# One matmul in five of an expert MLP's first layer reads 64 partitions instead of 128

## The chip, the cores and the metric

One core of a Trainium2 chip runs the whole program. The metric is the device time of one execution in microseconds, and what is compared is the median over several runs.

## The reference, cut to what matters

The program is one layer of a transformer over 4 sequences of 549 tokens (37 from an image, 512 from text) with 192 features: tokenizer, attention with 12 heads and a second attention to 64 memory rows, then a mixture of 8 experts of which each token takes two. The change lies in the experts' first product, `toks @ w1e`:

```
logits = x @ router_w.T                    # x: normalised h, [N, 192]
weights, sel = top_k(softmax(logits), 2)
toks = x[token_idx]                        # one row per (token, choice)
def mlp(w1e, w2e):                         # w1e [192, 768], w2e [768, 192]
    return gelu(toks @ w1e) @ w2e
ys = vmap(mlp)(w1, w2)                     # 8 experts
out[token] += gate * ys[expert of the choice]
```

## The kernel before, in words

The program has two parts on TensorE. In the first, up to about 480 us, it makes tokens, queries, keys and values, attention (lines 779 to 815: scores into the PSUM tensor `psS`, values into `psO`), the output projection and the router, from an order written out by `plan()`. TensorE, VectorE, ScalarE and GpSimd follow that order, and three PSUM banks (`rings`) pass between them. A bit of this part serves below as a source of durations: the router (lines 837 to 841) multiplies with `wr_a` over 128 partitions and then with `wr_b` over 64; transposes of the last token tile of a sequence read 37 partitions.

In the second part tokens are sorted by expert into 42 slot tiles of 128 rows (`SLOT_TILES`). For each slot tile GpSimd gathers 128 rows of the normalised tokens from HBM into `mx_in` (line 489), and TensorE does, in the order of its loop (lines 917 to 924):

- `slot_T(i + 2)`: two transposes of `mx_in` into `rings` (lines 868 and 872). VectorE splits them into a high part `xh` and a low part `xl`, both in the type F32R that TensorE multiplies in one pass.
- `down(i)`: 12 matmuls (line 904) of the hidden layer with `w2` into `psO`, 6 over 384 columns and 6 over 192.
- `hidden_T(i + 1)`: six transposes of the hidden layer `hg` (line 890).
- `up(i + 2)`: the first product, in two halves of 384 columns (`W`), each a group of five matmuls that accumulate in one PSUM bank (`group`, whose matmul is line 682).

The 192 features are 128 + 64. Features 0 to 127 take three of the five matmuls (high times high, low times high, high times low, from `w1a_high` and `w1a_low`). Features 128 to 191 take two. For these, `w1b` holds the high part of the 64 weight rows in partitions 0 to 63 and the low part in partitions 64 to 127 (line 478), and the token rows are stored twice in HBM (lines 443 and 444: columns 128 to 191, then the same 64 again), so that `xh[:, cur, P:2 * P]` and `xl[:, cur, P:2 * P]` have the 64 features in both halves of the partitions. One matmul over 128 partitions is then x times high plus x times low. `DL` is 64.

ScalarE applies gelu to `psS` (line 646) and rounds the transposed hidden layer (line 652), VectorE takes the difference (line 1205) and sums the results (lines 1212, 1214), ScalarE scales by the gate into `yb` (line 658), and GpSimd adds the 128 rows of `yb` to the output in HBM with an indirect DMA (line 510). Before each of these it waits until the one before has landed (line 509).

Of the kernel before, what the change touches and what calls it, by code (L numbers as in the profile page):

```python
# [38 lines left out]
P = 128  # L39
B = 4  # L40
D = 192
DL = D - P
# [154 lines left out]
def build(nc, a, out):  # L197
# [3 lines left out]
    with ctx:  # L201
# [12 lines left out]
        xh = ctx.enter_context(top("xh", [P, 2, 2 * P], F32R))  # L214
        xl = ctx.enter_context(top("xl", [P, 2, 2 * P], F32R))
# [89 lines left out]
        w1b = sb("w1b", [P, NE * DFF], F32R)  # L305
# [373 lines left out]
        def _(pe):  # L679
            def group(dst, pairs, **kw):  # L680
                for n, (l, r) in enumerate(pairs):
                    ins = pe.matmul(dst, l, r, start=(n == 0), stop=(n == len(pairs) - 1), **kw)  # L682
                return ins
# [190 lines left out]
            def up(i, cur, e):  # L874


                pe.wait_ge(s_mxT, i + 1)
                for half in range(2):
                    cols = bass.ds(e * DFF + half * W, W)
                    ins = group(psS[:, cur, half, 0:W],  # L880
                                [(xh[:, cur, 0:P], w1a[0][:, cols]), (xl[:, cur, 0:P], w1a[0][:, cols]),
                                 (xh[:, cur, 0:P], w1a[1][:, cols]),
                                 (xh[:, cur, P:2 * P], w1b[:, cols]), (xl[:, cur, P:2 * P], w1b[:, cols])])
                ins.then_inc(s_h, 1)

            def hidden_T(i, cur):
# [23 lines left out]
            for c in range(2):  # L910
                drained(pe, ("rank", c))
            slot_T(0, 0, 0)
            up(0, 0, load_expert(0))
            slot_T(1, 1, 0)
            hidden_T(0, 0)
            up(1, 1, load_expert(1))
            with pe.Fori(0, SLOT_TILES // 2 - 1) as pair:
                for u in range(2):
                    i = 2 * pair + u
                    e, e2 = load_expert(i), load_expert(i + 2)  # L920
                    slot_T(i + 2, u, pair + 1, True)
                    down(i, u, e)
                    hidden_T(i + 1, 1 - u)
                    up(i + 2, u, e2)
# [372 lines left out]
```

## Time and profile before

| | |
|---|---|
| median of 3 runs | 746.56 us (743.99 to 752.92) |
| the profiled execution's own time | 743.99 us |
| its span, first to last instruction | 741.9 us |
| mean granted TensorE clock | 0.875 |
| TensorE matmul busy, weight loads busy | 608.7 us (82%), 424.8 us (57%) |
| VectorE, ScalarE, GpSimd busy | 460.0, 353.3, 162.3 us |

PE is TensorE's matmuls, PEld its weight loads, which lie beside the matmuls. A PE record's end is modelled, so what counts below is the distance from one start to the next. 2.4 GHz is a granted clock of 1.0, and 1.2 GHz one of 0.5. In the rows `128*64` is rows by columns of the stationary operand, and so the first number is the partitions that a matmul contracts over.

### The profile page before, as it was taken

How to read it: one execution, taken by the hardware profiler on the slowest of the kernel's cores; microseconds unless marked ns; L12 is line 12 of the kernel's file. 1: busy time of each engine (PE TensorE's matmuls, PEld its weight loads, DVE VectorE, ACT ScalarE, POOL GpSimd, SP SyncE). 2: the span in 40 equal slices, each digit the busy share in tenths (PEclk: the TensorE clock that was granted, in tenths of full speed). 3: DMA queues.
4: the chain of work that ended last, by engine and by line, in shares of the span. 5: the costliest groups of instructions: out<-in, count | busy, mean ns of one | idle time of the engine just before them, and what ended most of it. 6: DMA issues, size and time to landing. Idle time of an engine off the chain costs nothing.

```text
span 741.9 us, 14665 instructions
## 1 busy us (share of the span) xinstructions
PE 608.7 (82%) x5165; PEld 424.8 (57%) x5166; DVE 460.0 (62%) x1026; ACT 353.3 (48%) x664; POOL 162.3 (22%) x116
## 2 busy tenths in 40 slices
PE   3868999899989899899899986400579999999993
PEld 1532454445555555455455544300469999999992
DVE  2459665667578756688567534589735555555551
ACT  3430265566645655565546783522024444444441
POOL 3000000000000000000001133455035556555652
PEclk9785698999989999999689998655579999999997
DMA  7056002500048010250121116532013333333222
GB/s 223 1 146 84 1 2 101 132 2 2 2 132 99 7 50 1 81 131 23 53 89 46 44 53 146 162 97 75 0 36 51 57 53 49 51 56 53 49 42 22
DMA packets 35163, 46.48 MB, mean 63 GB/s; under 512 B 7860, under 2 KB 29861, under 8 KB 35114
## 3 DMA queue, kind: packets, MB, share of 16 engines
q1 hardware_dynamic: 26720, 35.10, 18.7%
q0 software_dynamic: 8064, 9.64, 8.0%
q10 hardware_dynamic: 330, 1.07, 0.4%
q8 instruction: 33, 0.54, 0.3%
q14 instruction: 16, 0.13, 0.1%
HBM read 31.26 MB, written 14.19 MB: 61 GB/s over the span
## 4 chain that ended last, share of the span: by engine, by line
PE 59%; DVE 17%; ACT 7%; DMA 7%; issue 4%; SPq 3%; POOL 1%; DVEq 0%; ACTq 0%; POOLq 0%
PE rings L682 9%; PE psS L682 9%; PE psO L904 8%; PE psO L807 8%; PE psS L792 8%; PE rings L763 7%; DVE mx L1039 4%; PE rings L890 3%; DMA out<-yb,row 3%; SPq L426 2%; DMA stage<-in_w 2%; ACT pr L605 1%; PE rings L822 1%; ACT mrow L596 1%; DVE mt L1041 1%
## 5 line engine op out<-in xcount | busy, mean ns | idle before, releaser
L605 ACT ACTIVATE pr<-psS 128x732 f32<-128x732 f32 x180 | 138.9, 780 | 92.0 <-PE psS L792 91.6
L1039 DVE TENSOR_REDUCE mx<-rings 128x1 f32<-128x512 f32 x192 | 127.5, 687 | 77.3 <-PE rings L763 74.4
L763 PE MATMUL rings<-kst,qst 96*128 96x512 bf16 (+1 forms) x480 | 111.1, 336 | 10.7 <-DMA kst<-parts_transposed 6.2
L807 PE MATMUL psO<-pr,val 128*32 128x183 f32 x1440 | 98.2, 346 | 9.8 <-ACT oT L613 5.0
L480 POOL TENSOR_TENSOR w1a_low<-stage,w1a_high 128x1536 fp32r<-128x1536 f32 x4 | 13.8, 3442 | 421.8 <-ACT w1a_high L639 421.8
L792 PE MATMUL psS<-qst,kst 100*128 100x183 bf16 x720 | 91.7, 256 | 2.2 <-DMA qst<-mrow 2.2
L792 PEld LDWEIGHTS psS<-qst,kst 100*128 100x128 bf16 x720 | 53.1, 101 | 54.5 <-issue 40.0
L904 PE MATMUL psO<-w,hTh 128*128 x252 | 81.0, 370 | 1.3 <-DVE hTl L1205 1.3
L510 POOL DMA_INDIRECT out<-yb,row x42 | 66.4, 1582 | 69.6 <-ACT yb L658 56.2
L652 ACT ACTIVATE hTh<-rings 128x384 fp32r<-128x384 f32 x84 | 36.6, 489 | 76.0 <-PE rings L890 76.0
L763 PEld LDWEIGHTS rings<-kst,qst 96*128 96x128 bf16 (+1 forms) x480 | 38.4, 104 | 42.4 <-DVE mx L1039 13.7
L646 ACT ACTIVATE hg<-psS 128x768 f32<-128x768 f32 x42 | 34.2, 814 | 56.4 <-PE psS L682 56.4
L807 PEld LDWEIGHTS psO<-pr,val 128*32 128x32 f32 x1440 | 29.3, 111 | 54.7 <-issue 34.0
L904 PE MATMUL psO<-w,hTl 128*128 x252 | 57.5, 255 | 0.0
L1205 DVE TENSOR_TENSOR hTl<-rings,hTh 128x384 fp32r<-128x384 f32 x84 | 42.9, 553 | 18.3 <-ACT hTh L652 18.3
L489 POOL DMA_INDIRECT mx_in<-normalised,row x42 | 41.6, 989 | 44.6 <-DVEq L1191 24.1
L904 PEld LDWEIGHTS psO<-w,hTh 128*128 128x128 f32 x252 | 47.5, 188 | 1.5 <-issue 1.5
L904 PEld LDWEIGHTS psO<-w,hTl 128*128 128x128 f32 x252 | 47.5, 191 | 0.0
L855 PE MATMUL psO<-sel,hot 128*128 128x126 f32 x40 | 9.5, 422 | 34.9 <-DVEq L1183 34.9
L1212 DVE COPY ysum<-psO 128x192 f32<-128x192 f32 x42 | 15.0, 358 | 35.6 <-PE psO L904 35.6
L1041 DVE TENSOR_REDUCE mt<-rings 128x8 f32<-128x512 f32 x48 | 32.9, 685 | 6.5 <-PE rings L763 5.4
L1197 DVE CAST xh<-rings 128x256 fp32r<-128x256 f32 x42 | 17.8, 425 | 29.2 <-PE rings L872 29.2
(170 smaller groups left out, 1119.4 us busy)
## 6 DMA issues: line engine op xcount, KB each, us to landing
stage<-in_w SPq DMA_DIRECT2D x10, 768.0 KB, 4.2
parts_transposed<-partsT SPq DMA_DIRECT2D x4, 1440.0 KB, 5.1
kst<-parts_transposed SPq DMA_DIRECT2D x72, 80.0 KB, 3.2
qst<-parts_transposed SPq DMA_DIRECT2D x72, 68.6 KB, 3.0
stage<-in_w SPq DMA_DIRECT2D x8, 384.0 KB, 5.7
rows<-in_txt SPq DMA_DIRECT2D x4, 384.0 KB, 7.5
out<-rows SPq DMA_DIRECT2D x16, 96.0 KB
normalised<-rows SPq DMA_DIRECT2D x16, 96.0 KB
```

The costliest lines, as they stand in the source:

```text
L489: pool.indirect_dma_start(out=mx_in[:, i % 2, :], out_offset=None, in_=xrow, in_offset=bass.IndirectOffsetOnAxis(ap=row[:, i:i + 1], axis= ...
L510: pool.indirect_dma_start(out=out, out_offset=bass.IndirectOffsetOnAxis(ap=row[:, i:i + 1], axis=0), in_=yb[:, i % 2, :], in_offset=None, ...
L605: act.activation(pr[:, n % 3], psS[:, n % 2, :, 0:2 * QC], ACT.Exp, scale=HD ** -0.5).then_inc(s_exp, 1)
L652: act.activation(hTh[:, cur, half * W:(half + 1) * W], ring[1 + half][:, 0:W], ACT.Copy).then_inc(s_hThi, 1)
L682: ins = pe.matmul(dst, l, r, start=(n == 0), stop=(n == len(pairs) - 1), **kw)
L763: ins = pe.matmul(bank(s + (0,))[r:r + n, c:c + k1 - k0], qst[sl][0:KQ, h, t * P:t * P + n], kst[sl][0:KQ, h, k0:k1], start=True, stop=True)
L792: ins = pe.matmul(psS[:, n % 2, j // 2, (j % 2) * QC:(j % 2 + 1) * QC], kst[sl][0:KM, h, k * P:(k + 1) * P], qst[sl][0:KM, h, c * QC:(c + ...
L807: ins = pe.matmul(psO[32 * j:32 * j + VW, 0:QC], val[sl][:, k, h, :], rhs, start=(k == 0), stop=(k == TT - 1))
L904: ins = pe.matmul(*x, start=(c == 0 and x is wide), stop=(c == FC - 1 and x is wide))
L1039: ins = dve.tensor_reduce(mx[0:n, g % 2, t, j:j + 1], bank(s + (0,))[0:n, :], AX, ALU.max)
L1041: ins = dve.tensor_reduce(mt[0:n, g % 2, t], bank(s + (0,))[0:n, :].rearrange("p (j l k) -> p j l k", j=GH, l=2), AX, ALU.max)
L1205: dve.tensor_tensor(hTl[:, cur, cols], ring[1 + half][:, 0:W], hTh[:, cur, cols], ALU.subtract).then_inc(s_hT, 1)
```

## The change

In `up`, the last matmul of each group, low part of the last 64 features times `w1b`, takes partitions 0 to 63 of both operands instead of all 128. It therefore no longer adds the product of the low part of the tokens and the low part of the weights of these features. The other four matmuls of the group keep 128 partitions. No instruction is added, removed or moved.

```diff
@@ -880,7 +880,7 @@
                     ins = group(psS[:, cur, half, 0:W],
                                 [(xh[:, cur, 0:P], w1a[0][:, cols]), (xl[:, cur, 0:P], w1a[0][:, cols]),
                                  (xh[:, cur, 0:P], w1a[1][:, cols]),
-                                 (xh[:, cur, P:2 * P], w1b[:, cols]), (xl[:, cur, P:2 * P], w1b[:, cols])])
+                                 (xh[:, cur, P:2 * P], w1b[:, cols]), (xl[0:DL, cur, P:2 * P], w1b[0:DL, cols])])
                 ins.then_inc(s_h, 1)
```

## Rows read from the trace of the kernel before

**Rows 1.** The page: granted clock in 40 slices, and the chain by line.

```profile
PEclk9785698999989999999689998655579999999997
...
PE rings L682 9%; PE psS L682 9%; PE psO L904 8%; PE psO L807 8%; PE psS L792 8%; PE rings L763 7%; DVE mx L1039 4%; PE rings L890 3%; DMA out<-yb,row 3%; SPq L426 2%; DMA stage<-in_w 2%; ACT pr L605 1%; PE rings L822 1%; ACT mrow L596 1%; DVE mt L1041 1%
```

**Rows 2.** Stretch 560 to 720: length, busy of each engine, PEclk, DMA share, GB/s.

```profile
560.00:720.00 160.00, 160.00 (x1103) 158.26 (x1102) 94.90 (x222) 74.26 (x148) 93.22 (x73) 1.00 0.32 52
```

**Rows 3.** The chain through one slot tile: start us, us, what.

```profile
603.11 1.72 PE psO L904 x12
604.83 0.66 PE rings L890 x6
605.49 1.76 PE psS L682 x10
607.25 0.11 PE rings L868
607.36 0.11 PE rings L872
```

**Rows 4.** Timeline, PE then PEld, around the matmul that changes: start us, us, what.

```profile
606.03 0.34 PE L682 MATMUL psS<-w1b,xl 128*128 x1
606.21 0.34 PE L682 MATMUL psS<-w1a_high,xh 128*128 x1
...
605.86 0.19 PEld L682 LDWEIGHTS psS<-w1b,xl 128*128 128x128 f32 x1
```

**Rows 5.** Timeline, PE then PEld: 128-partition matmuls, 37-partition transposes, 128 again.

```profile
207.34 0.49 PE L792 MATMUL psS<-qst,kst 100*128 100x183 bf16 x4
207.77 0.24 PE L714 MATMUL rings<-identb,qk_parts 37*128 37x37 bf16 x3
207.94 0.39 PE L763 MATMUL rings<-kst,qst 96*128 96x512 bf16 x1
...
207.76 0.14 PEld L714 LDWEIGHTS rings<-identb,qk_parts 37*128 37x128 bf16 x3 [0.15 <-issue]
```

**Rows 6.** Timeline, PEld, the router's matmuls over 64 partitions and what follows.

```profile
263.32 0.29 PEld L682 LDWEIGHTS rings<-wr_b,xT_b 64*128 64x128 f32 x2
263.64 0.16 PEld L807 LDWEIGHTS psO<-pr,val 128*32 128x32 f32 x8
```

**Rows 7.** Timeline, PE then PEld, first 128*128 loads after a 128*64 stage.

```profile
98.09 0.91 PE L682 MATMUL rings<-wqkv_a,xT_a 128*128 128x384 f32 x2
98.84 0.49 PE L682 MATMUL rings<-wqkv_b,xT_b 65*128 65x384 f32 x1
...
98.20 0.19 PEld L682 LDWEIGHTS rings<-wqkv_a,xT_a 128*128 128x128 f32 x1
98.52 0.19 PEld L682 LDWEIGHTS rings<-wqkv_b,xT_b 65*128 65x128 f32 x1
```

**Rows 8.** Timeline, PE: three transposes after a switch, and six in the slot loop.

```profile
222.27 0.55 PE L822 MATMUL rings<-cst,oT 128*128 128x128 f32 x3
...
604.67 0.82 PE L890 MATMUL rings<-cst,hg 128*128 128x128 f32 x6
```

**Rows 9.** Timeline, POOL then ACT, the end: scatters of tiles 38, 39, 41.

```profile
721.33 1.57 POOL L510 DMA_INDIRECT out<-yb,row  x1 [2.76 <-DMA out<-yb,row]
725.62 1.55 POOL L510 DMA_INDIRECT out<-yb,row  x1 [2.71 <-DMA out<-yb,row]
...
734.26 1.55 POOL L510 DMA_INDIRECT out<-yb,row  x1 [2.79 <-DMA out<-yb,row]
...
724.00 0.46 ACT L658 ACTIVATE yb<-ysum,gate_of 128x192 f32<-128x192 f32 x1
...
728.14 0.46 ACT L658 ACTIVATE yb<-ysum,gate_of 128x192 f32<-128x192 f32 x1
```

**Rows 10.** Timeline, PE, first slot tile at a granted clock of 0.5.

```profile
544.91 0.52 PE L682 MATMUL psS<-w1a_low,xh 128*128 x1
545.23 0.52 PE L682 MATMUL psS<-w1b,xh 128*128 x1
```

## The prediction

> **What bounds the kernel now.** I read the page first, for the chain by line [rows 1]: it is TensorE in most places, the three lines of the slot loop (904, 890 and the psS share of 682) among them, and only in the loop does the change have instructions. The busy time of each engine in a stretch of that loop comes next [rows 2]: in 160 us TensorE's matmuls are busy 160 us and its weight loads 158.26, VectorE 94.90, ScalarE 74.26, GpSimd 93.22, at a granted clock of 1.0 (2.4 GHz) throughout. So TensorE has no hole there, and each nanosecond that it gains or loses in a tile is the kernel's. The chain through one tile says how its 4.36 us are made up [rows 3]: 1.72 for the 12 matmuls of `down`, 0.66 for six transposes, 1.76 for the ten matmuls of `up`, 0.11 for each of two transposes. The third view is the timeline around the edited matmul [rows 4]. It starts at 606.03 and the next at 606.21, 0.176 us per matmul by the sum of ten (1.76 / 10). At 2.4 GHz its 384 columns need 0.160 us. Its own weights were loaded from 605.86 on, while the matmul before it was running: in this row of equal matmuls a load is hidden.
>
> **The matmul itself: nothing.** The 384 columns still stream past, 0.160 us, and the load is still 128 columns wide. The loads of the 64-partition router matmul show it [rows 6]: two of them take 0.29 us together, that is 0.19 for one and 0.10 to 0.11 between their starts, which is what a 128-partition load takes (0.19 each, [rows 7]). A load of 64 partitions is not quicker, and it was hidden anyway. No instruction goes, so the gain side of the sum is 0.
>
> **The change of height: a stop before it.** What the row of before doesn't have in `up` is a neighbour of another height, but elsewhere the trace does. Four score matmuls over 100 partitions start at 207.34, three transposes over 37 partitions follow at 207.77, a matmul over 96 at 207.94 [rows 5]. A score matmul has 183 columns, 0.076 us at 2.4 GHz. Four of them with a first one some 0.01 longer end their streaming at 207.34 + 0.01 + 4 x 0.076 = 207.66, or 207.67 with rounding. The next load starts at 207.76, and its row has 0.15 us idle before it with no semaphore named ("issue"). So from the end of streaming to the first load of the other height it takes 0.10 us, where in the slot loop a load starts while the matmul before is still streaming [rows 4]. The way back costs the same: the three transposes stream 37 columns each (0.015 us), their starts are 0.025 to 0.04 apart, and the 96-partition matmul starts 0.17 after the first of them, some 0.09 later than a fourth transpose would have. The router, which is the edited shape (64*128 beside 128), has the same stop [rows 6]: two loads of 0.11 each and 0.32 from the first to the next load of another shape leave 0.10. I take 0.097 us from the end of streaming. In the edited group the matmul before would have held the engine 0.176 with a streaming of 0.160, so the stop adds 0.097 - 0.016 = 0.081 us to the distance between starts. If the 0.016 is not slack that the stop can use, it adds 0.097. Those are the two ends, 0.08 and 0.10.
>
> **And the load behind it, in the open.** After the stop the first load isn't hidden any more, since it starts only then. Its price [rows 7]: the first matmul with `wqkv_a` after a stage of another shape starts with its load at 98.09, the second load comes at 98.20, the second matmul at 98.52 (there the load of the next begins), the third at 98.84. So the first takes 0.43 and the second 0.32, though they are equal: the 0.11 of a 128-column load is laid open. For a transpose the same is cheaper [rows 8]: three after a switch take 0.55, where six in a row take 0.82, that is 0.27 + 5 x 0.11, so three should take 0.49; 0.055 is laid open. Below, this part could cost nothing if the load ran ahead of the stop; above, 0.11.
>
> **The sum.** Each group has its short matmul last, so each has two changes of height, four in a tile. Into the short one (two per tile): 0.081 + 0.105 = 0.186. Out of it to `w1a_high`, `xh` of the second half (one): 0.186. Out of it to the transposes of `slot_T` (one): 0.081 + 0.055 = 0.136, say 0.14. A tile costs 3 x 0.186 + 0.14 = **0.70 us** more, 5.06 instead of 4.36. By the ends it is between 4 x 0.08 = 0.32 (no load laid open) and 4 x 0.21 = 0.82.
>
> The Trainium skill (TensorEngine Tiling, Key Properties) says that "changing tiling mode (not just tile) drains the TensorE", and lists 64 rows as a mode of its own. [...]
>
> **How often, and what hides it.** There are 42 tiles. In the first, TensorE still has the clock at 0.5 (matmuls 0.32 apart [rows 10]), where I expect the stops to cost up to twice as much; this and the short waits for gathers around it I leave against each other. In the loop nothing hides the loss, since TensorE has no hole [rows 2], and whoever waits for it (gelu, the rounding, `yb`, the scatters) only waits longer. The end is different [rows 9]. The last scatters are 4.30 us apart, each waiting for the landing of the one before, which is nearly the period of a tile, and the one of tile 39 goes out at 725.62 though its `yb` was ready at 724.00 + 0.46 = 724.46. With 5.06 us per tile this queue of 1.16 us dissolves. The end then follows from `yb` of tile 39: + 0.3 to the issue, tile 40's `yb` 4.14 + 0.70 later (728.14 + 0.46 - 724.46, plus the edited `up(41)` between), then its scatter, and 4.30 more: 9.45 us instead of 734.26 - 724.46 = 9.80. So 41 tiles count in full, the last one's loss is covered, and 0.35 comes back: 41 x 0.70 - 0.35 = **28.4 us**. The profiled execution of 743.99 becomes 772.4. The median shown is 2.57 above the profiled one, so the forecast for it is 746.56 + 28.4 = **775.0 us**, 3.8% slower.
>
> **Rivals.** (a) The load is hidden, only the stop is paid. For it: loads that run under the matmul before [rows 4]. Against it: the load is laid open after each switch [rows 7, 8]. Cost 4 x 0.08 x 41 = 13 us, time 760. The Trainium skill (TensorE: Matmul & The Clock Gate, The mechanism) has a rule on this side, that loads are pulled ahead of matmuls in flight where row groups don't conflict or the background weight buffer is the target; by it the time would be this rival's. I give it 0.10.
>
> (b) No stop at all, not slower: a 64-partition matmul that starts at partition 0 is run as a 128-partition one with the lower half idle, or the F32R kind is treated otherwise than the F32 and bf16 of the switches in the trace [rows 5 to 8]. It decides if the load of `w1b,xl` still starts together with the matmul before. Then nothing changes, 746.6, and with the scatters just as close as before no second effect follows. For it only that no F32R switch stands in the trace; against it that the 37 and 64 partitions there [rows 5, 6] start at partition 0 too. 0.07.
>
> (c) The stop is longer for this kind, or the 0.016 can't be used: 4 x 0.206 x 41 = 34 us, 780. It is inside the range; the load records in the slot loop are the same 0.19 us [rows 4] as in the router's switch [rows 6]. 0.15.
>
> (d) The granted clock. TensorE would be without streaming or load for some 0.4 us of each 5.06. If the clock fell to 0.5, matmuls would be 0.32 apart [rows 10] and not 0.176, 1.8 times as far; the loop is 41 x 4.36 = 179 us, so a tenth of it at that level adds some 14 us to the 28, and half of it some 70. Against it: the slices of the attention part, with a change of shape at each score and value stage, hold 0.9 or more in most places [rows 1]. 0.05, over 785.
>
> **How the numbers follow.** The forecast as summed, 768 to 779, has 0.60; (c) 0.15, (a) 0.10, (b) 0.07, (d) 0.05, and 0.03 for something faster than before, for which I see no mechanism. The range is 765 to 783: it takes in (c), leaves out (a), (b), (d), and widens the likeliest case by the 4 us by which the runs of before differ from their median either way. A measurement of this kernel can tell about 2% from no change, which is 15 us: faster 0.02, within 2% 0.13 (most of (a), all of (b)), slower 0.85.
>
> **What would show it.** In the changed kernel the load of `w1b,xl` starts about 0.26 us after the start of the matmul before it and no longer together with it, the matmul after it comes 0.28 to 0.29 behind that load, the period between two `slot_T` is about 5.06 us, the PEld row has some 0.2 us without work four times a tile, and the last scatters no longer wait for a landing except the very last. The stretches before 540 us are unchanged. I would be wrong if the loads stay under the matmul before (b), if the next matmul comes 0.176 after the load (a), or if the clock in the loop isn't 1.0 (d).

## The result: 3.7% slower

| | before | changed |
|---|---|---|
| median | 747.84 us (4 runs) | 776.97 us (4 runs) |
| lowest run | 743.99 us | 772.41 us |
| profiled execution, its time | 743.99 us | 772.41 us |
| its span | 741.9 us | 770.6 us |

Ratio 1.0365, 95% interval 1.0267 to 1.0465. It compares the faster executions of both kernels, without the one of 787.25 us and three more of the changed kernel at 794 to 795 us, and so isn't the quotient of the medians, 1.039. A second series on another occasion gave 1.0348 (1.0252 to 1.0444), which is no verdict by itself. The forecast was 775.0 us for the median and 772.4 for the profiled execution.

The time of one and the same kernel varies by up to 3%: in one series the kernel before took 746.38 us at a mean granted clock of 0.882 and 768.65 at 0.835. So below each verdict on the loop rests on its period (the time from one slot tile to the next), read from the trace, and the ratio stands beside it.

First the page of the changed kernel: its granted clock in 40 slices and its busy times.

```profile
PE 638.3 (83%) x5165; PEld 419.5 (54%) x5166; DVE 460.0 (60%) x1026; ACT 353.4 (46%) x664; POOL 162.5 (21%) x116
...
PEclk9785698999999899998799986555899999999998
```

VectorE has 460.0 us of work as before, ScalarE 353.4 for 353.3. TensorE "works" 30 us more with the same 5165 matmuls, though no matmul has more to do: its records run through the stops shown below, so busy time alone would mislead here. Weight loads went from 424.8 to 419.5.

Where the time went is seen in stretches. The first two rows are of the kernel before, the others of the changed one (length, busy of each engine, granted clock, DMA).

```profile
0.00:541.00 541.00, 422.37 (x3906) 242.24 (x3908) 351.33 (x774) 268.04 (x496) 56.43 (x34) 0.84 0.27 68
541.00:720.00 179.00, 176.98 (x1198) 173.78 (x1198) 103.16 (x240) 80.66 (x159) 99.63 (x78) 0.99 0.31 51
```

```profile
0.00:541.00 541.00, 421.89 (x3905) 241.89 (x3906) 351.47 (x774) 268.19 (x496) 56.45 (x34) 0.84 0.28 68
541.00:749.00 208.00, 206.34 (x1200) 169.15 (x1200) 103.52 (x240) 80.75 (x159) 100.15 (x79) 0.99 0.26 44
```

Up to 541 us the two executions are alike, with the same granted clock. Then the same stretch of matmuls, 1198 records before and 1200 now, takes 208 us and not 179. The weight loads fill 169 of 208 us where they filled 174 of 179: that is the hole in a row that was full. The chain through one slot tile, against [rows 3]:

```profile
599.78 2.34 PE psS L682 x10
602.12 0.26 PE rings L868
602.37 0.11 PE rings L872
602.48 1.72 PE psO L904 x12
604.20 0.66 PE rings L890 x6
604.86 0.17 PE psS L682
```

From one `up` to the next it is 604.86 - 599.78 = 5.08 us, where it was 4.36. The ten matmuls went from 1.76 to 2.34 and the first transpose behind them from 0.11 to 0.26; `down` and the six transposes are the same. And the timeline of that `up`, PE and then PEld, against [rows 4]:

```profile
600.14 0.34 PE L682 MATMUL psS<-w1b,xh 128*128 x1
600.41 0.44 PE L682 MATMUL psS<-w1b,xl 64*128 x1
600.78 0.44 PE L682 MATMUL psS<-w1a_high,xh 128*128 x1
601.06 0.34 PE L682 MATMUL psS<-w1a_high,xl 128*128 x1
...
600.41 0.18 PEld L682 LDWEIGHTS psS<-w1b,xl 64*128 64x128 f32 x1 [0.25 <-issue]
600.78 0.19 PEld L682 LDWEIGHTS psS<-w1a_high,xh 128*128 128x128 f32 x1 [0.18 <-issue]
```

The load of `w1b,xl`, 64 partitions now, starts at 600.41, with its own matmul and 0.27 us after the matmul before it, where it used to start together with that one. 0.25 us of idle weight path stand before it, with no semaphore named. The next load comes 0.37 us later, again after a hole of 0.18, and the matmul that it belongs to holds the engine 0.28. Three distances of 0.27, 0.37 and 0.28 stand where there were three of 0.175 (to the nanosecond 0.268, 0.366 and 0.279, the median over the tiles).

The end answers to [rows 9]. POOL's scatters, then the rows of `yb`:

```profile
753.70 1.55 POOL L510 DMA_INDIRECT out<-yb,row  x1 [3.51 <-ACT yb L658]
758.61 1.55 POOL L510 DMA_INDIRECT out<-yb,row  x1 [3.35 <-ACT yb L658]
762.91 1.55 POOL L510 DMA_INDIRECT out<-yb,row  x1 [2.75 <-DMA out<-yb,row]
...
752.97 0.46 ACT L658 ACTIVATE yb<-ysum,gate_of 128x192 f32<-128x192 f32 x1
```

The scatter of tile 39 (753.70) follows its `yb` (ready 753.43) at once, tile 40's waits for `yb` too, and only the last one waits for a landing.

### The profile page after: what moved, and what is told of

Its sections match the earlier page's. It is cut to its first block, busy times and chain, and to the rows that moved or that the text cites. A ratio compares the mean times of both kernels' runs of the same rounds, so it can differ in the third digit from the quotient of the medians.

```text
span 770.6 us, 14665 instructions
## 1 busy us (share of the span) xinstructions
PE 638.3 (83%) x5165; PEld 419.5 (54%) x5166; DVE 460.0 (60%) x1026; ACT 353.4 (46%) x664; POOL 162.5 (21%) x116
## 4 chain that ended last, share of the span: by engine, by line
PE 63%; DVE 17%; ACT 7%; DMA 5%; issue 4%; SPq 3%; POOL 1%; DVEq 0%; ACTq 0%; POOLq 0%
PE psS L682 13%; PE rings L682 9%; PE psO L904 9%; PE psO L807 8%; PE psS L792 8%; PE rings L763 7%; DVE mx L1039 4%; PE rings L890 4%; SPq L426 2%; DMA stage<-in_w 2%; PE rings L868 1%; ACT pr L605 1%; PE rings L822 1%; ACT mrow L596 1%; DVE mt L1041 1%
## 5 line engine op out<-in xcount | busy, mean ns | idle before, releaser
L682 PE MATMUL psS<-w1a_high,xh 128*128 x84 | 36.7, 437 | 1.1 <-DVE xl L1199 1.1
L682 PE MATMUL psS<-w1b,xl 64*128 x84 | 36.9, 439 | 0.0
```

## Experiments

Four questions: is it the height (64 against 128 partitions) or just fewer partitions; is the price per change of height or per short matmul; is the load really laid open; and how long is the stop itself.

### 96 partitions

```diff
-(xl[0:DL, cur, P:2 * P], w1b[0:DL, cols])
+(xl[0:3 * DL // 2, cur, P:2 * P], w1b[0:3 * DL // 2, cols])
```

> The last matmul of each group reads 96 partitions instead of 64 (leaves out the product of the low part of the tokens with the low part of the weights for half of the last 64 features). Theory 1, the cost is a stop at each change between a matmul of 64 and one of over 64 partitions, plus the weight load laid open behind it: 96 partitions are treated as 128 (the trace of before has 96, 100 and 65 partitions beside 128 without a stop), so the period between two slot tiles is 4.36 us, that of the kernel before, and the time is within 2 us of before, ratio 1.00. Rival 2, any matmul with fewer partitions than its neighbours costs extra: period about 5.08 us and ratio about 1.037, as in the changed kernel, or something between.

Measured: 0.9957 (0.991 to 1.0003). The chain through a tile:

```profile
601.09 1.73 PE psO L904 x12
...
603.47 1.76 PE psS L682 x10
...
605.45 0.57 PE psO L904 x4
```

605.45 - 601.09 = 4.36 us, the period of before to the hundredth. Fewer partitions as such cost nothing (and win nothing); 64 do.

### The short matmuls side by side

```diff
-                    ins = group(psS[:, cur, half, 0:W], pairs)
+                    ins = group(psS[:, cur, half, 0:W], pairs if half == 0 else pairs[4:] + pairs[:4])
```

(`pairs` is the changed kernel's list, the short matmul last.)

> The changed kernel with the 64-partition matmul last in the first half and first in the second half, so that the two stand side by side in a tile: still two short matmuls per tile, but two changes of height in place of four. Theory 1, the price is per change: from the changed kernel's trace the first half's two changes cost 0.39 us and the second half's 0.33; left are one into the pair (0.20) and one out of `w1b,xh` ... that is, into the pair 0.20 and from the pair back to 128 partitions 0.19, so the period is about 4.36 + 0.39 = 4.75 us and the time about 16 us over before, ratio 1.02. The load of the second short matmul is hidden again, start to start 0.176 us. Rival 3, the price is per short matmul: period stays at 5.08 us, ratio 1.037.

Measured: period 4.73 us (701.06 to 705.79 in the chain), as theory 1 said; still two short matmuls per tile, so a price per short matmul is out.

```profile
701.06 2.14 PE psS L682 x10
...
705.79 0.35 PE psS L682 x2
```

Its timeline, PE and then PEld, shows the pair:

```profile
701.43 0.34 PE L682 MATMUL psS<-w1b,xh 128*128 x1
701.70 0.61 PE L682 MATMUL psS<-w1b,xl 64*128 x2
702.24 0.44 PE L682 MATMUL psS<-w1a_high,xh 128*128 x1
...
701.69 0.29 PEld L682 LDWEIGHTS psS<-w1b,xl 64*128 64x128 f32 x2 [0.25 <-issue]
702.24 0.19 PEld L682 LDWEIGHTS psS<-w1a_high,xh 128*128 128x128 f32 x1 [0.25 <-issue]
```

Two loads in 0.29 us behind one hole: the second starts 0.11 after the first, while the first matmul runs, and is hidden. Only my start to start of 0.176 for the pair was wrong, since the first one's open load lies in that distance: the three distances from 701.43 to 702.24 make 0.81 us, 0.81 - 3 x 0.175 = 0.285. To the nanosecond (median over the tiles) they are 0.268, 0.279 and 0.264: a stop of 0.093 on the way in, the short load in the open for 0.104, and a stop of 0.089 on the way out.

The executions were 1.0335 (1.0246 to 1.0424) of before, some 9 us more than the loop explains (25 by the ratio, 16 by the loop). In the profiled one the clock had been lower ahead of the loop (mean granted clock 0.81 up to 559 us, where the kernel before has 0.84 up to 541):

```profile
0.00:559.00 559.00, 443.26 (x3905) 253.31 (x3906) 354.08 (x774) 269.04 (x496) 56.50 (x34) 0.81 0.26 66
```

These are the same 3905 matmuls, none of them edited, 18 us longer. So the kernel ran once more, beside the changed one on the same chip.

> The kernel with the two short matmuls side by side once more. Its loop period was 4.73 us as theory 1 said, but its executions were 23 us over before and not 16: in the profiled one TensorE's granted clock was 0.5 for 209 us before the loop instead of 172, which lies ahead of every changed instruction. If that is chance from execution to execution, this run gives a ratio nearer 1.02 (763 to 768 us beside 750) and the loop again 4.73 us. If the order in the loop has a cost outside it, the ratio stays at 1.03.

Measured: 1.0273 (1.0185 to 1.0361), lowest execution 766.47 us, period 4.73 us again. The interval takes in both 1.02 and 1.03. I read it as chance in the clock ahead of the loop: in this series the kernel before, too, ranged from 746.38 to 768.65 us, and in the profiled execution the clock was at 0.5 for 239 us ahead of the loop, which began at 565.0 us, against 209 us and 559.6 the first time. The changed kernel run again, below, shows the same (202 us and 554.1, after 172 us and 541.1). But the executions don't exclude a small effect of its own.

> The changed kernel once more, on the same chip as the kernel with two changes of height, for the difference between them: the loops differ by 41 x 0.35 = 14 us. Period 5.08 us, ratio to before 1.035 to 1.04. If the price were per short matmul, both kernels would have the same time.

Measured: 1.0348 (1.0252 to 1.0444), period 5.08 us. The executions of before spread so far in this series that neither ratio is a verdict by itself, and the two intervals overlap. What separates the two kernels is the period, 5.08 us against 4.73.

### A second short matmul per group

```diff
-(xh[:, cur, P:2 * P], w1b[:, cols]), (xl[0:DL, ...
+(xh[0:DL, cur, P:2 * P], w1b[0:DL, cols]), (xl[0:DL, ...
```

> The changed kernel with also the matmul before the short one at 64 partitions (high part of the tokens times the high weights; it leaves out both products with the low weights of the last 64 features): four short matmuls per tile, four changes of height. Theory 1, the price is per change: period 5.08 us as in the changed kernel, ratio to before about 1.037. Rival 3, the price is per short matmul: the extra 0.72 us doubles, period 5.8 us, ratio about 1.077.

Measured: ratio 1.0473 (1.0391 to 1.0555), lowest execution 771.13 us. The profiled one has the same period as the changed kernel:

```profile
600.77 0.26 PE rings L868
...
603.51 2.33 PE psS L682 x10
605.85 0.26 PE rings L868
```

605.85 - 600.77 = 5.08 us, with four short matmuls per tile in place of two. The price is per change of height. The interval of the ratio lies above the expected 1.037 though the period is equal. The executions ranged from 771 to 796 us, and the lowest, 771.13, is beside the changed kernel's 772.41, so I go by the loop; what lengthened the others stays open.

### The change in the second half alone

```diff
+                    k = P if half == 0 else DL
-(xl[0:DL, cur, P:2 * P], w1b[0:DL, cols])
+(xl[0:k, cur, P:2 * P], w1b[0:k, cols])
```

> The change in the second half of each group pair alone, the first half as before: one short matmul and two changes of height per tile, the way out leading to the two transposes of the next slot tile. Theory 1 from the changed kernel's trace: into it 0.093 stop beyond 0.175, then 0.19, and 0.055 laid open at the transposes, 0.34 in all, period 4.70 us, time about 13 us over before. If a change out to a transpose cost as much as one to a matmul, 0.39: period 4.75 us. Rival 3 (per short matmul) says half of 0.72, 4.72 us, and is not told apart by this run.

```profile
700.51 1.96 PE psS L682 x10
702.47 0.26 PE rings L868
...
705.22 0.88 PE psS L682 x5
```

Period 4.70 us (4.71 by these rows), 0.34 over before; the first half then costs 0.72 - 0.34 = 0.38. The way out to a transpose is 0.05 cheaper than to a matmul. (Ratio of two executions 1.0289, 1.0213 to 1.0364, again with a low clock ahead of the loop.)

### A narrower load

(In short: the group is written out here as single calls, and `-` is the call with the changed kernel's operands.)

```diff
-    ins = pe.matmul(psS[:, cur, half, 0:W], xl[0:DL, cur, P:2 * P], w1b[0:DL, cols], ...)
+    ins = pe.matmul(psS[0:72, cur, half, 0:W], xl[0:DL, cur, P:P + 72], w1b[0:DL, cols], ...)
```

> The changed kernel, the stationary operand of the short matmul cut from 128 to 72 columns (its product is then added for 72 of the 128 slots only). Nothing changes in the number of stops or in the columns streamed. Theory 1 says that the load behind a stop lies in the open; its time goes by columns, so 56 columns less of 0.109/128 us save 0.048 us in each of two groups, period 4.98 us instead of 5.08. Rival (a), only stops are paid and the whole 0.19 after the short one is a longer stop: period stays at 5.08 us.

Measured in the timeline of PEld:

```profile
650.50 0.19 PEld L883 LDWEIGHTS psS<-w1b,xh 128*128 128x128 f32 x1
650.94 0.14 PEld L884 LDWEIGHTS psS<-w1b,xl 64*72 64x72 f32 x1 [0.25 <-issue]
651.26 0.14 PEld L868 LDWEIGHTS rings<-cst,mx_in 128*128 128x128 f32 x1 [0.19 <-issue]
```

From the short load to the next load 0.32 us in place of 0.37, with the same 384 columns streamed and the same holes. Twice per tile that makes a period of 4.99 us, the expected 4.98. So the load behind a stop does lie in the open, and rival (a) is out. (Its two executions took 789.16 and 794.17 us; in the profiled one the clock was at 0.5 for 236 us ahead of the loop, 64 more than in the kernel before, so their ratio of 1.0541, 1.0406 to 1.0675, says nothing on this.)

### Fewer columns ahead of the stop

(In short again, as above.)

```diff
+    some = bass.ds(e * DFF + half * W, W // 2)
-    pe.matmul(psS[:, cur, half, 0:W], xh[:, cur, P:2 * P], w1b[:, cols], ...)
+    pe.matmul(psS[:, cur, half, 0:W // 2], xh[:, cur, P:2 * P], w1b[:, some], ...)
```

> The changed kernel, the matmul ahead of the short one cut from 384 to 192 columns (high part of the tokens times `w1b` is added for half of the hidden columns only). Four changes of height as before. In the changed kernel 0.268 us lie between the start of that matmul and that of the short one: 0.160 of streaming and 0.108 that should not depend on the columns. If the stop counts from the end of streaming with a fixed length, the distance is 0.080 + 0.108 = 0.188 us and the period 5.08 - 2 x 0.08 = 4.92 us. If a stop were a share of the matmul or hid under it, the distance would stay at 0.27 or fall to about 0.13 (half).

```profile
652.12 0.25 PE L885 MATMUL psS<-w1b,xh 128*128 x1
652.30 0.44 PE L887 MATMUL psS<-w1b,xl 64*128 x1
652.66 0.44 PE L884 MATMUL psS<-w1a_high,xh 128*128 x1
```

Distance 0.180 us (652.12 to 652.30), period 4.90 us, so each of the 192 columns left out was worth 0.088 / 192 us and not 0.080 / 192. That corrects a number of mine. 0.088 for 192 columns is half of the 0.175 for 384 without a stop, so these F32R matmuls hold the engine 0.457 ns per column, all of it needed. The 192-column matmuls of `down` agree: the next one starts 0.09 us later in every run. The stop is what stays, 0.268 - 0.175 = 0.093 and 0.180 - 0.088 = 0.092, the same for both lengths. (Ratio of two executions 1.0307, 0.9873 to 1.0741: unclear, as expected of so few.)

### The short matmul left out

```diff
-(xh[:, cur, P:2 * P], w1b[:, cols]), (xl[0:DL, cur, P:2 * P], w1b[0:DL, cols])
+(xh[:, cur, P:2 * P], w1b[:, cols])
```

> The last matmul of each group left out altogether (the low part of the tokens times the last 64 features' weights is missing): four matmuls per half, all of 128 partitions. If TensorE alone sets the loop, a tile costs two matmuls of 0.176 less, 4.36 - 0.35 = 4.01 us, 41 tiles give 14 us, ratio about 0.98. Rival: the chain of scatters, 4.30 us from one to the next at the end of the kernel before, takes over as the bound: period 4.30 us, about 2.5 us gained, ratio 0.997. The landing takes 3.2 to 3.3 us in the loop and 3.55 at the end, so something between, 4.0 to 4.3, is possible; which engine waits for what in the trace tells it.

Measured: 0.992 (0.9825 to 1.0014), unclear, and a span of 741.3 us in the trace for 741.9. Two matmuls per tile are gone and 14 us did not come. The period begins at 4.1 to 4.2 us, not 4.01, and grows to 4.3 and 4.4 in the second half of the loop; the loop takes 174.5 us for 179.7 and the end behind it 25.2 for 21.5. The waits from 560 to 720 us (us in total, times, longest), first of this kernel and then of the one before:

```profile
POOL out L510 <- DMA out<-yb,row: 45.0, 31, 1.5
POOL out L510 <- ACT yb L658: 8.5, 5, 2.4
PEld rings L868 <- DMA mx_in<-normalised,row: 7.2, 19, 0.7
```

```profile
POOL out L510 <- ACT yb L658: 53.4, 36, 1.8
```

and its chain near the end:

```profile
646.27 3.51 DMA out<-yb,row
649.82 0.75 issue
650.57 3.59 DMA out<-yb,row
```

One scatter every 4.3 us, each waiting for the landing of the one before. In this stretch of the kernel before GpSimd waited for `yb` 36 times and never for the landing; here it waits for the landing 31 times and for `yb` 5 times. How far the second bound lies from the first is read from the scatters themselves. Tile 3's and tile 36's are

```profile
568.25 1.57 POOL L510 DMA_INDIRECT out<-yb,row  x1 [1.80 <-issue]
711.34 1.59 POOL L510 DMA_INDIRECT out<-yb,row  x1 [1.52 <-DMA out<-yb,row]
```

and (711.34 - 568.25) / 33 = 4.34 us. My expectation that a landing takes 3.2 to 3.3 us in the loop was wrong, it takes 3.4 to 3.6 there too. So the slot loop of before, at 4.36 us, stood only 0.02 us per tile away from a second bound. TensorE can run ahead of it for a while, at 4.1 to 4.2 us per tile, and the end, 3.7 us longer, pays that back. TensorE's own wait in this kernel is for the gather, which the same engine issues between two scatters.

## Why the prediction held, and where it was off

**TensorE is the bound and nothing hides a loss:** so it was. The loop grew from 179.7 to 208.3 us (first to last `slot_T`), 28.6 us, and the span by 28.7; the stretch ahead of it grew by 0.3, and the end behind it shrank by 0.3.

**The matmul itself gains nothing:** right. 96 partitions give the old period to the hundredth, and the load of 64 partitions takes 0.18 us for 0.19.

**A stop at each change of height:** right, and per change, not per short matmul (periods 4.36, 4.73, 5.08, 5.08 us for 0, 2, 4 and 4 changes, the last with twice the short matmuls). Its size was the term that was off. I took 0.081, because I gave an F32R matmul 0.160 us of streaming and let the remaining 0.016 of its 0.176 be slack that the stop could use. The runs show no such slack: 0.457 ns per column, and 0.093 on top on the way in, 0.087 to 0.089 on the way out. That lies between the two ends I had named (0.08 and 0.10), nearer the upper one. The 0.097 itself was a little too long as well. To the nanosecond the matmuls of 183 columns in [rows 5] start 0.079 us apart, not 0.076, and the stop behind the last of them is 0.092.

**The load laid open, 0.105, and 0.055 for a transpose:** right. 0.279 - 0.175 = 0.104 behind the way out to a matmul, the same 0.104 for the short one's own load (0.279 from short to short in the pair side by side), 0.05 less where a transpose follows, and a load of 56 columns less saves 0.047.

**A tile costs 0.70:** it cost 0.72. The parts as measured make 2 x 0.093 + 2 x 0.087 + 3 x 0.104 + 0.055 = 0.73.

**What was switched in [rows 7] and [rows 8]:** not the height. The matmul ahead of both, at 97.77 and at 221.94, has 96 rows and 37 columns; the 128*64 stage that [rows 7] names lies one stage further back (97.56). At the second place the trace of before reads, PE and then PEld:

```profile
221.77 0.24 PE L792 MATMUL psS<-qst,kst 100*128 100x183 bf16 x1
221.94 0.40 PE L763 MATMUL rings<-kst,qst 96*37 96x512 bf16 x2
...
221.94 0.10 PEld L763 LDWEIGHTS rings<-kst,qst 96*37 96x37 bf16 x2 [0.15 <-issue]
```

A load of 37 columns waits out the columns of the matmul before (0.079 us) and another 0.09, between two matmuls of over 64 rows. So a stop of the same length stands at this change of width. The prediction took the price of the open load from changes of width, and it proved the same for changes of height. Not every change of width does it: a load of 128*64 starts 0.02 us after a 128*128 matmul (97.45 and 97.43). No experiment here changed a width of 37 or 32.

**The first tiles, left against each other:** off by more than the rest. In the first three periods the loss was 15.27 - 13.99 = 1.28 us and not 3 x 0.72 = 2.16. In the kernel before TensorE stood still for 0.46 us ahead of the third `slot_T`. The trace names no semaphore for it; I take it for the gather, issued at 546.76. In the changed one this wait is gone, as the stops of `up(1)` have used it:

```profile
550.22 0.32 PE L868 MATMUL rings<-cst,mx_in 128*128 128x128 f32 x1 [0.46 <-issue]
```

```profile
551.17 0.33 PE L868 MATMUL rings<-cst,mx_in 128*128 128x128 f32 x1
```

With 0.3 given back at the end and 0.3 more ahead of the loop, 41 x 0.72 - 0.9 - 0.3 + 0.3 = 28.6 us. The prediction's 28.4 is right to 0.3 us partly by luck, because two errors, 0.8 too little in the tile and 0.9 too much in the first tiles, cancel. They cancel in this pair of executions: in the changed kernel's second trace, with the clock at 0.5 through all of the first tile, the first three periods make 16.55 us and not 15.27. The expectation of up to twice the price at that clock was fair: in the first tile of the trace shown, the three distances around the first short matmul are 0.45, 0.62 and 0.48 us where they were 0.32 each, 0.59 more in place of 0.39.

**The end gives 0.35 back:** it gave 0.3, by the mechanism named: the queue of scatters dissolved, and only the last waits for a landing.

**Rivals.** (a) is out by the narrow load, (b) by the trace, (c) is half right: of its two conditions, a longer stop or that the 0.016 can't be used, the second came true, but its price of 0.206 for each change did not, the mean is 0.72 / 4 = 0.18, because the stop is shorter than 0.097 and one of the four loads is a transpose's; (d) did not come: the granted clock is 0.99 from 541 to 749 us, as in the loop of before, though the weight path stands empty for 0.25 + 0.18 us twice a tile.

What I had not seen is what the omitted matmul brought out: the gain side of any such edit is capped. The prediction had the number, scatters 4.30 us apart beside a tile of 4.36, and used it only for the end. This rests on the waits and distances of one trace; the executions, 0.9825 to 1.0014, only bound the gain.

## What to carry to other kernels

Before cutting the partitions of one matmul in an accumulation group, look in the trace for a place where 64 and 128 partitions already follow each other, and take the distance between the starts there: saved rows of the array save no time, and each change of height costs a stop of about 0.09 us and a weight load in the open. Where short matmuls are needed, put them side by side, and count changes, not matmuls. A change of width to 37 columns shows the same stop in the trace, so look for those too. And before saving time on the bounding engine, compute the period of the next chain (here a scatter that waits for the landing of the one before), since it says how much of the saving can arrive.

## What the runs showed of the hardware

- A matmul over 64 partitions behind one over 128 starts its load only 0.092 to 0.093 us after the columns of the one before are through, whether these are 192 or 384, and one over 128 behind one over 64 only after 0.087 to 0.089 (F32R, at a granted clock of 1.0). 96 partitions beside 128 show nothing of the kind. The Trainium skill (TensorEngine Tiling (Array Packing), Key Properties) says that a change of tiling mode drains TensorE. Every change between 64 and 128 partitions here agrees.
- F32R matmuls stream 0.457 ns per column, 0.175 us for 384 and 0.088 for 192; bf16 ones of 183 columns follow each other in 0.079, 0.43 ns per column.
- A scatter of 128 rows lands 3.4 to 3.6 us after its issue, and where each waits for the one before, one goes out every 4.34 us.
- How long the clock stays at 0.5 ahead of the loop differs from execution to execution of one program (172 us in the profiled run of the changed kernel, 202 in its second one), and the time of one kernel varies by up to 3% with it (746.38 us at a mean clock of 0.882, 768.65 at 0.835), nearly as much as the change itself.
